# Two max layers of a graph network: tails worked in seven column sets, products of own rows beside the gathering of run ends, list rows stored four places at a time

## The chip, the cores and the metric

One core of one Trainium2 chip runs the whole program in one launch. The metric is device time in microseconds, the median of three executions. One more execution was recorded by the hardware profiler; it has its own time, and durations of single instructions come from it.

## The reference

A graph of 3125 nodes with 128 features and 103125 edges, sorted by destination. Two layers take for each node the maximum over its in-neighbours' rows, then two layers sum over in-neighbours with one weight matrix for each of 8 relations:

```python
def _sage_conv_max(x, src, dst, W_l, W_r, b, num_nodes):
    aggr = jax.ops.segment_max(x[src], dst, num_segments=num_nodes)
    out = aggr @ W_l + b + x @ W_r
    return out / jnp.maximum(jnp.linalg.norm(out, axis=-1, keepdims=True), 1e-12)

h = relu(layernorm(x)); h = relu(sage(h, W_l1, W_r1, b1)); h = relu(sage(h, W_l2, W_r2, b2))
x = x + h;              h = relu(layernorm(x))
# twice: h = relu(segment_sum(einsum('nd,rde->rne', h, W)[rel, src], dst) + h @ SW + b)
x = x + h
```

## The kernel before

The program is written by engine, with semaphores set by hand. An engine works its own instructions in the order in which they are written; DMAs are issued by SP (SyncE) and by POOL (GpSimd, the indirect ones), each from its own queue in order.

**Nodes and windows.** A tile is 128 nodes; 3125 nodes are 25 tiles (NT). The destinations are cut into 125 windows (NW) of 25 consecutive nodes (NB). DVE first sorts each window's edges (`pre_dve`): of the edges of one node into one tile the first two go into `V_d`, the rest go to a list of the window, up to 176 places (LCAP), in the order of destinations. A check at the end of this part sets a flag, for which all engines wait: when some limit is broken, the program runs its general branch (`general_...`) and not the fast one.

**A max layer** (`max_layer(l)` in each of `fast_sp`, `fast_act`, `fast_pe`, `fast_dve`, `leftovers(l)` in `fast_pool`). For 50 slabs (SLABS, two per tile) SP loads a row of `V_d` broadcast to 128 partitions into `v_ring` (4 slots), ScalarE or DVE turns it into one-hot columns in `hot_ring` (L1859, L1863, L2297), TensorE multiplies the tile's rows, kept as three bfloat16 parts in `h_parts`, with these columns (L1974), and DVE takes the maximum into `acc` (L2328) in two halves of 1564 columns. `acc` holds features by nodes. Beside it, POOL gathers the rows of the lists out of the table in DRAM, one place of all 125 windows at a time, into `ring` (four groups of 16 places, L1773), DVE scans them in place with a running maximum that starts anew where the destination changes (L2311, two after each half slab from `leftover_slab(g)` on), and SP stores each group of 16 places to `rows_d` (L1638), 10 slabs after the group's first.

**The tail of a max layer.** The last row of each destination's run holds its maximum. POOL waits for the stored groups and gathers these run ends, 25 DMAs (L1780, one for each of the 25 nodes of a window). TensorE transposes them (L1981) and DVE merges them into `acc` (L2342). Then TensorE forms for each tile `acc @ W_l + h @ W_r` (L1987, L1988), `hT` being the own rows with features on partitions, in sets of four tiles, one set to a PSUM bank (`QUADS`: six sets of 4 tiles and one of 1). DVE adds the bias (L2348), squares and sums all 25 tiles at once (L2351, L2352), ScalarE takes the root (L1817), DVE inverts and normalises (L2355, L2357 or L2360); in the second layer DVE goes on with the residual and the layer norm (L2362, L2191 to L2198). The new rows `h_m` are stored to the next table (L1608, L1609), split into three bfloat16 parts (L1821, L2203, L1827, L2205) and transposed again (L1928, L1824). SP issues the next layer's first loads behind the store of the table.

Behind the second max layer begin the two sum layers; SP loads `v2` for them (L1673) and DVE compares it with the lane number (L2380).

## Time and profile before

| | |
|---|---|
| median of 3 executions | 2159.81 us (2158.07 to 2160.25) |
| the profiled execution | 2161.88 us |
| its span, first to last instruction | 2159.9 us |
| busy, share of the span | PE 74%, PEld 54%, DVE 68%, ACT 49%, POOL 43% |
| chain that ended last, by engine | PE 45%, DVE 24%, issue 19%, POOL 6%, DMA 4% |
| granted TensorE clock, mean | 0.883 |
| preparation of the edges, up to the flag | to 181 us |
| first slab of the first max layer | 498 us |
| last maximum of the first max layer, first slab of the second | 747 us, 828 us |
| last maximum of the second max layer, first matmul of the sum layers | 1089 us, 1206 us |

PE is TensorE's matmul, PEld its weight load, DVE VectorE, ACT ScalarE, SPq SP's DMA queue. In a chain of waits each row is an instruction or transfer that the end of the program hangs on, followed back from the end. In a timeline the bracket behind a row tells how long the engine sat idle before it and what it waited for. "issue" is time in which the engine waited for nothing that the profile shows. A float32 matmul is two instructions.

### The profile page before, as it was taken

How to read it: one execution, taken by the hardware profiler on the slowest of the kernel's cores; microseconds unless marked ns; L12 is line 12 of the kernel's file. 1: busy time of each engine (PE TensorE's matmuls, PEld its weight loads, DVE VectorE, ACT ScalarE, POOL GpSimd, SP SyncE). 2: the span in 40 equal slices, each digit the busy share in tenths (PEclk: the TensorE clock that was granted, in tenths of full speed). 3: DMA queues.
4: the chain of work that ended last, by engine and by line, in shares of the span. 5: the costliest groups of instructions: out<-in, count | busy, mean ns of one | idle time of the engine just before them, and what ended most of it. 6: DMA issues, size and time to landing. Idle time of an engine off the chain costs nothing.

```text
span 2159.9 us, 43885 instructions
## 1 busy us (share of the span) xinstructions
PE 1600.7 (74%) x17157; PEld 1158.4 (54%) x17157; DVE 1459.8 (68%) x4115; ACT 1059.1 (49%) x1767; POOL 931.0 (43%) x956
## 2 busy tenths in 40 slices
PE   0001488647888736888823699999998699999998
PEld 0001488643444334444413577777776577777776
DVE  2996999916999737989927555555554555555554
ACT  0002100008787407767601566666666466666664
POOL 4000000007777135777440555555553555555553
PEclk9998555558999967999966799999999799999999
DMA  1001000027787307777510633333331533333332
GB/s 48 0 0 52 24 2 13 1 43 271 259 261 260 125 25 243 246 249 256 183 50 0 205 106 115 109 103 115 114 91 34 194 100 114 115 99 113 115 90 64
DMA packets 104487, 248.76 MB, mean 115 GB/s; under 512 B 34146, under 2 KB 64704, under 8 KB 101522
## 3 DMA queue, kind: packets, MB, share of 16 engines
q1 hardware_dynamic: 66816, 169.38, 21.9%
q0 software_dynamic: 37456, 76.49, 13.6%
q8 instruction: 137, 2.24, 0.4%
q14 instruction: 78, 0.64, 0.1%
HBM read 212.08 MB, written 33.72 MB: 114 GB/s over the span
## 4 chain that ended last, share of the span: by engine, by line
PE 45%; DVE 24%; issue 19%; POOL 6%; DMA 4%; ACT 1%; SPq 1%; DVEq 0%; POOLq 0%; ACTq 0%
PE ps L2024 19%; PE ps L2010 13%; DVE acc L2328 11%; PE ps L2034 6%; PE ps L2047 4%; POOL ring L1773 3%; DVE ring L2311 2%; POOL ends L1780 2%; DVE run_f L2093 1%; PE ps L1974 1%; DVE hot_ring L2297 1%; DMA rows<-ring 1%; DMA ring<-table,list_idx 1%; DVE add_f L2091 1%; POOL raw L1747 1%
## 5 line engine op out<-in xcount | busy, mean ns | idle before, releaser
L1890 ACT CAST R<-ps 128x384 bf16<-128x384 f32 x1500 | 598.1, 507 | 262.7 <-PE ps L2010 262.7
L1974 PE MATMUL ps<-hot_ring,h_parts 128*128 128x391 bf16 x2400 | 441.2, 335 | 94.0 <-DVE acc L2328 58.0
L2024 PE MATMUL ps<-M,R 128*128 128x200 bf16 x4500 | 431.1, 250 | 1.0 <-issue 1.0
L2024 PEld LDWEIGHTS ps<-M,R 128*128 128x128 bf16 x4500 | 374.2, 98 | 82.0 <-issue 78.5
L1773 POOL DMA_INDIRECT ring<-table,list_idx x352 | 353.4, 1004 | 149.9 <-issue 105.0
L1790 POOL DMA_INDIRECT RL<-table,lidx_t x250 | 237.0, 948 | 363.5 <-PE ps L2034 308.4
L1974 PEld LDWEIGHTS ps<-hot_ring,h_parts 128*128 128x128 bf16 x2400 | 223.9, 99 | 311.3 <-issue 121.4
L2405 DVE COPY S<-ps 128x200 f32<-128x200 f32 x250 | 91.8, 367 | 391.1 <-PE ps L2034 391.1
L2328 DVE TENSOR_TENSOR acc<-acc,ps 128x1564 f32<-128x1564 f32 x196 | 347.9, 1777 | 6.7 <-PE ps L1974 6.5
L2010 PE MATMUL ps<-h_parts,hot 128*32 128x384 bf16 x6000 | 293.2, 331 | 44.3 <-issue 22.9
L1793 POOL DMA_INDIRECT RL<-table,lidx_t x250 | 266.6, 1067 | 77.3 <-issue 77.3
L2388 DVE TENSOR_SCALAR M<-key_no,key_t 128x200 bf16<-128x200 bf16 x1500 | 293.3, 286 | 0.0
L1863 ACT ACTIVATE hot_ring<-dist,one_c 128x3128 bf16<-128x3128 bf16 x67 | 194.4, 2902 | 86.7 <-PE ps L1974 85.5
L1944 PE MATMUL ps<-hots 128*128 128x41 bf16 (+1 forms) x2000 | 175.1, 268 | 62.7 <-DVE hots L2246 62.7
L1859 ACT ACTIVATE dist<-v_ring,minus_lane 128x3128 bf16<-128x3128 bf16 x67 | 194.4, 2902 | 52.2 <-DMA v_ring<-V_d 46.7
L2010 PEld LDWEIGHTS ps<-h_parts,hot 128*32 128x32 bf16 x6000 | 139.3, 97 | 142.2 <-issue 85.2
L1944 PEld LDWEIGHTS ps<-hots 128*128 128x128 bf16 x2000 | 173.2, 150 | 64.6 <-DVE hots L2246 37.1
L2034 PE MATMUL ps<-M,RL 128*128 128x200 bf16 x1500 | 169.6, 249 | 0.0
L2311 DVE SCALAR_TENSOR_TENSOR ring<-ring,list_same 125x128 f32<-125x128 f32 x352 | 123.3, 350 | 14.5 <-DMA ring<-table,list_idx 8.2
L2034 PEld LDWEIGHTS ps<-M,RL 128*128 128x128 bf16 x1500 | 131.8, 98 | 0.0
L1912 PE MATMUL ps<-bad,ones 128*1 128x1 f32 x2 | 0.2, 164 | 168.2 <-DVE bad L2177 168.2
L1758 POOL MEMSET x<- 128x128 f32 x1 | 0.2, 204 | 281.1 <-DVEq L2288 281.1
(256 smaller groups left out, 1177.7 us busy)
## 6 DMA issues: line engine op xcount, KB each, us to landing
v_ring<-V_d SPq DMA_DIRECT2D x100, 781.2 KB, 6.7
v<-lane_d SPq DMA_DIRECT2D x62, 768.0 KB
rows<-ring SPq DMA_DIRECT2D x22, 1000.0 KB
RL<-table,lidx_t POOLq DMA_INDIRECT x500
ring<-table,list_idx POOLq DMA_INDIRECT x352
table<-h_parts SPq DMA_DIRECT2D x2, 2304.0 KB
table<-sum_st SPq DMA_DIRECT2D x1, 1536.0 KB
table<-h_m SPq DMA_DIRECT2D x1, 1536.0 KB
```

Of the source, the lines that this page charges most:

```text
L1773: pool.indirect_dma_start(out=ring[:, s, k, :], out_offset=None, in_=table[l], in_offset=bass.IndirectOffsetOnAxis(ap=list_idx[:, at:at + ...
L1790: pool.indirect_dma_start(out=RL[:, s, 0, :], out_offset=None, in_=table[2 + m], in_offset=bass.IndirectOffsetOnAxis(ap=lidx_t[:, 0, w:w + ...
L1793: pool.indirect_dma_start(out=RL[:, s, 1, :], out_offset=None, in_=table[2 + m], in_offset=bass.IndirectOffsetOnAxis(ap=lidx_t[:, 1, w:w + ...
L1859: act.activation(dist[:, :], v_ring[:, kk % VRING, :], ACT.Square, bias=minus_lane1[:, :]).then_inc(dist_ready, 1)
L1890: act.copy(R[:, n % RRING, :], ps[:, n % GRING, 0:3 * D]).then_inc(r_ready, 1)
L1944: mm = pe.matmul(ps[:, 4 * (sg % 2) + i, v * width:(v + 1) * width], buf[:, 0:P, c], buf[:, HI_ROWS:HI_ROWS + width, c], start=(j == 0), s ...
L1974: mm = pe.matmul(ps[:, 4 * half + n, 0:BANK_N], h_parts[:, i, part, :], hot_ring[:, kk % HRING, c:c + BANK_N], start=(part == 0), stop=(pa ...
L2010: mm = pe.matmul(ps[t * CAP:(t + 1) * CAP, n % GRING, 0:3 * D], hot2[:, ss % 3, c:c + CAP], h_parts[:, 4 * q + t, :, :].rearrange("p c d - ...
L2024: mm = pe.matmul(ps[:, 6, 0:NKEYS], R[:, n % RRING, part * D:(part + 1) * D], M[:, ww % MRING, q, :], start=(q == 0 and part == 0), stop=F ...
L2034: mm = pe.matmul(ps[:, 6, 0:NKEYS], RL[:, s, c, part * D:(part + 1) * D], M[:, ww % MRING, CHUNKS + c, :], start=False, stop=(c == 1 and p ...
L2328: dve.tensor_tensor(part, part, full, ALU.max).then_inc(acc_done, 1)
L2388: dve.tensor_scalar(M[:, ww % MRING, q, :], key_no[:, :], key_t[:, q, w:w + 1], None, ALU.is_equal)
```

## The change

- **List rows.** `rows_d` is laid out by pieces: four places (PIECE_ROWS) of all windows lie together, row 0 is the zero row. SP stores each piece by itself, the first of a group 7 slabs after the group's first slab, the others one slab later each. The gather of run end b waits only for the pieces that hold the first 6(b+1)+40 places, and reads only that part. DVE's preparation checks that no window's list is longer there, and works out the new row numbers.
- **Tail on TensorE.** The bias is now a product (ones by `b_max`, started in each bank), and with the own rows' products it is issued ahead of the products of `acc`, between the transposes of the run ends. The transposes use banks 6 and 7 in turn.
- **Tail on ScalarE and DVE.** All steps go by the seven sets, each engine's steps in a software pipeline: in round r, step s works set r - s. The squares are ScalarE's. The table is stored set by set. TensorE waits in the second layer for the parts of a set only when it comes to its slabs.

```diff
+    return 6 * (b + 1) + 40
...
+            def store_rows(l, piece):
+                g, j = piece // GROUP_PIECES, piece % GROUP_PIECES
+                s, r0 = ring_use(l, g)[0], PIECE_ROWS * j
+                rows = rows_d[l][1:1 + NW * LCAP, :].rearrange("(p w r) d -> p w r d", w=NW, r=PIECE_ROWS)
+                sp.wait_ge(scanned, LCAP * l + PIECE_ROWS * (piece + 1))
+                sp.dma_start(rows[piece], ring[0:NW, s, r0:r0 + PIECE_ROWS, :]).then_inc(rows_stored[s][j], 16)
...
-                    if stored < LGROUPS and leftover_slab(stored) + 10 <= k:
+                    while (stored < LGROUPS * GROUP_PIECES and
+                           leftover_slab(stored // GROUP_PIECES) + 7 + stored % GROUP_PIECES <= k):
                         store_rows(l, stored)
                         stored += 1
-                for g in range(stored, LGROUPS):
-                    store_rows(l, g)
+                for piece in range(stored, LGROUPS * GROUP_PIECES):
+                    store_rows(l, piece)
...
+                for q, i0, n in QUADS:
+                    sp.wait_ge(ready, done + q + 1)
+                    if q < 6:
+                        sp.dma_start(rows[:, i0:i0 + n, :], tile[:, i0:i0 + n, :]).then_inc(table_out[t], 16)
+                    else:
+                        sp.dma_start(table[t][FT * P:NODES, :], tile[0:rest_n, FT, :]).then_inc(table_out[t], 16)
...
-                for g in range(LGROUPS - LRING, LGROUPS):
-                    s, n = ring_use(l, g)
-                    pool.wait_ge(rows_stored[s], 16 * (n + 1))
                 for b in range(NB):
+                    need = pieces_for_end(b)
+                    for piece in range(pieces_for_end(b - 1) if b else 0, need):
+                        s, n = ring_use(l, piece // GROUP_PIECES)
+                        pool.wait_ge(rows_stored[s][piece % GROUP_PIECES], 16 * (n + 1))
                     pool.indirect_dma_start(
-                        out=ends[:, b, :], out_offset=None, in_=rows_d[l],
-                        in_offset=bass.IndirectOffsetOnAxis(ap=end_idx[:, b:b + 1], axis=0)).then_inc(end_in, 16)
+                        out=ends[:, b, :], out_offset=None, in_=rows_d[l][0:1 + need * PIECE_ROWS * NW, :],
+                        in_offset=bass.IndirectOffsetOnAxis(ap=end_idx[:, b:b + 1], axis=0)).then_inc(quad_in[b // 4], 16)
...
+                    stages = (square, norm_root, first_part, second_part, turned_quad)
+                else:
+                    stages = (square, norm_root, square_centred, spread_root, first_part, second_part, turned_quad)
+                for at in range(7 + len(stages) - 1):
+                    for lag in range(len(stages)):
+                        if 0 <= at - lag < 7:
+                            stages[lag](*QUADS[at - lag])
...
+                    if l and k % 8 == 0:
+                        pe.wait_ge(part2_quad, k // 8 + 1)
...
+                def self_product(q, i0, t):
+                    pe.matmul(ps[:, q, 0:t * P], ones[0:1, :], b_max[l][0:1, :].unsqueeze(1).broadcast_to([1, t, D]),
+                              start=True, stop=False)
+                    for i in range(t):
+                        pe.matmul(ps[:, q, i * P:(i + 1) * P], hT[:, (i0 + i) * P:(i0 + i + 1) * P], w_r[l][:, :],
+                                  start=False, stop=False)
+                def merged_product(q, i0, t):
+                    for i in range(t):
+                        mm = pe.matmul(ps[:, q, i * P:(i + 1) * P], acc[:, (i0 + i) * P:(i0 + i + 1) * P], w_l[l][:, :],
+                                       start=False, stop=(i == t - 1))
+                    mm.then_inc(o_full, 1)
+                def turn_ends(q, i0, t):
+                    if q >= 2:
+                        pe.wait_ge(merged, 7 * l + q - 1)
+                    pe.wait_ge(quad_in[q], 16 * t * (l + 1))
+                    for i in range(t):
+                        mm = pe.transpose(ps[:, 6 + q % 2, i * P:i * P + NW], ends[0:NW, i0 + i, :], ident[0:NW, 0:NW])
+                    mm.then_inc(ends_full, 1)
+
                 pe.wait_ge(acc_done, 2 * SLABS * (l + 1))
+                self_product(*QUADS[0])
+                turn_ends(*QUADS[0])
+                for q in range(1, 5):
+                    turn_ends(*QUADS[q])
+                    self_product(*QUADS[q])
+                self_product(*QUADS[5])
+                turn_ends(*QUADS[5])
+                turn_ends(*QUADS[6])
+                pe.wait_ge(merged, 7 * (l + 1))
+                for q in range(6):
+                    merged_product(*QUADS[q])
+                self_product(*QUADS[6])
+                merged_product(*QUADS[6])
                 for q, i0, t in QUADS:
+                    pe.wait_ge(h_quad, 7 * l + q + 1)
                     for i in range(t):
-                        mm = pe.transpose(ps[:, q, i * P:i * P + NW], ends[0:NW, i0 + i, :], ident[0:NW, 0:NW])
-                    mm.then_inc(ends_full, 1)
-                pe.wait_ge(merged, 7 * (l + 1))
-                for q, i0, t in QUADS:
-                    for i in range(t):
-                        cols = slice((i0 + i) * P, (i0 + i + 1) * P)
-                        pe.matmul(ps[:, q, i * P:(i + 1) * P], acc[:, cols], w_l[l][:, :], start=True, stop=False)
-                        mm = pe.matmul(ps[:, q, i * P:(i + 1) * P], hT[:, cols], w_r[l][:, :], start=False, stop=True)
-                    mm.then_inc(o_full, 1)
-                pe.wait_ge(o_done, 7 * (l + 1))
-                turn_h(l + 2, h_m)
+                        mm = pe.transpose(ps[:, q, i * P:(i + 1) * P], h_m[:, i0 + i, :], ident[:, :])
+                    mm.then_inc(hT_full, 1)
...
+            step(dve.tensor_scalar(gid_v[:, :], fw["b"][:, :], 0.0, None, ALU.max))
+            step(dve.scalar_tensor_tensor(out=add_f[:, :], in0=gid_v[:, :], scalar=-6.0, in1=order_f[:, :],
+                                          op0=ALU.mult, op1=ALU.add))
+            step(dve.tensor_reduce(bad[:, 8:9], add_f[:, :], AX.X, ALU.max))
...
+            step(dve.tensor_scalar(bad[:, 8:9], bad[:, 8:9], 40.0, None, ALU.is_gt))
+            step(dve.tensor_tensor(bad[:, 0:1], bad[:, 0:1], bad[:, 8:9], ALU.add))
...
-            step(dve.tensor_scalar(cnt_e[:, :], cnt_e[:, :], cnt_b[:, 0:1], list_base[:, :], ALU.subtract, ALU.add))
-            step(dve.tensor_tensor(cnt_e[:, :], cnt_e[:, :], cnt_h[:, :], ALU.mult))
-            dve.tensor_scalar(end_idx[:, :], cnt_e[:, :], float(NW * LCAP), None, ALU.add).then_inc(list_ready, 1)
+            in_piece, in_piece_i = lst_a[:, 0:NB], lst_a[:, NB:2 * NB].bitcast(I32)
+            step(dve.tensor_scalar(cnt_e[:, :], cnt_e[:, :], cnt_b[:, 0:1], -1.0, ALU.subtract, ALU.add))
+            step(dve.tensor_copy(in_piece_i, cnt_e[:, :]))
+            step(dve.tensor_scalar(in_piece_i, in_piece_i, PIECE_ROWS - 1, None, ALU.bitwise_and))
+            step(dve.tensor_copy(in_piece, in_piece_i))
+            step(dve.tensor_scalar(cnt_e[:, :], cnt_e[:, :], float(NW), list_base[:, :], ALU.mult, ALU.add))
+            step(dve.scalar_tensor_tensor(out=cnt_e[:, :], in0=in_piece, scalar=float(1 - NW), in1=cnt_e[:, :],
+                                          op0=ALU.mult, op1=ALU.add))
+            dve.tensor_tensor(end_idx[:, :], cnt_e[:, :], cnt_h[:, :], ALU.mult).then_inc(list_ready, 1)
...
+                def norm_sum(q, i0, n):
+                    dve.wait_ge(o_sq, 7 * l + q + 1)
+                    dve.tensor_reduce(st[:, 1, i0:i0 + n], rest_m[:, i0:i0 + n, :], AX.X, ALU.add).then_inc(o_sum, 1)
+
+                def normed(q, i0, n, target):
+                    dve.wait_ge(o_root, 7 * l + q + 1)
+                    step(dve.tensor_scalar(st[:, 3, i0:i0 + n], st[:, 2, i0:i0 + n], NORM_EPS, None, ALU.max))
+                    step(dve.reciprocal(st[:, 3, i0:i0 + n], st[:, 3, i0:i0 + n]))
+                    return dve.scalar_tensor_tensor(out=target[:, i0:i0 + n, :], in0=ps_quad(q, n), scalar=0.0,
+                                                    in1=quad_over(3, i0, n), op0=ALU.max, op1=ALU.mult)
+
+                def next_h(q, i0, n):
+                    normed(q, i0, n, h_m).then_inc(h_quad, 1)
+
+                def centred(q, i0, n):
+                    xs, cen = x2[:, i0:i0 + n, :], o_t[:, i0:i0 + n, :]
+                    step(normed(q, i0, n, o_t))
+                    step(dve.tensor_tensor(xs, xs, cen, ALU.add))
+                    step(dve.tensor_reduce(st[:, 0, i0:i0 + n], xs, AX.X, ALU.add))
+                    step(dve.tensor_scalar(st[:, 0, i0:i0 + n], st[:, 0, i0:i0 + n], -1.0 / D, None, ALU.mult))
+                    dve.tensor_tensor(cen, xs, quad_over(0, i0, n), ALU.add).then_inc(cen_quad, 1)
+
+                def variance(q, i0, n):
+                    dve.wait_ge(c_sq, q + 1)
+                    dve.tensor_reduce(st[:, 1, i0:i0 + n], rest_m[:, i0:i0 + n, :], AX.X, ALU.add).then_inc(c_sum, 1)
+
+                def layer_normed(q, i0, n):
+                    dve.wait_ge(c_root, q + 1)
+                    step(dve.reciprocal(st[:, 3, i0:i0 + n], st[:, 2, i0:i0 + n]))
+                    dve.scalar_tensor_tensor(out=h_m[:, i0:i0 + n, :], in0=o_t[:, i0:i0 + n, :], scalar=0.0,
+                                             in1=quad_over(3, i0, n), op0=ALU.max, op1=ALU.mult).then_inc(h_quad, 1)
+
+                def rest(q, i0, n):
+                    dve.wait_ge(part0_quad, 7 * l + q + 1)
+                    dve.tensor_tensor(rest_m[:, i0:i0 + n, :], h_m[:, i0:i0 + n, :], h_parts[:, i0:i0 + n, 0, :],
+                                      ALU.subtract).then_inc(rest_quad, 1)
+
+                def third_part(q, i0, n):
+                    dve.wait_ge(part1_quad, 7 * l + q + 1)
+                    dve.tensor_tensor(h_parts[:, i0:i0 + n, 2, :], rest_m[:, i0:i0 + n, :], h_parts[:, i0:i0 + n, 1, :],
+                                      ALU.subtract).then_inc(part2_quad, 1)
...
+                    stages = (norm_sum, next_h, rest, third_part)
                 else:
-                    step(dve.scalar_tensor_tensor(out=o_t[:, :, :], in0=o_t[:, :, :], scalar=0.0, in1=over(st[:, 3, :]),
-                                                  op0=ALU.max, op1=ALU.mult))
-                    step(dve.tensor_tensor(x2[:, :, :], x2[:, :, :], o_t[:, :, :], ALU.add))
-                    dve.wait_ge(table_out[1], 32)
-                    layer_norm(4, x2[:, :, :], o_t[:, :, :], rest_m[:, :, :], h_m[:, :, :])
-                dve.wait_ge(h_ready, l + 2)
-                split(l + 2, h_m[:, :, :], rest_m[:, :, :])
+                    dve.wait_ge(table_out[1], 112)
+                    stages = (norm_sum, centred, variance, layer_normed, rest, third_part)
```

TensorE, end of the first max layer, before (`ends` are the run ends, `acc` the maxima, `hT` the own rows):

```order
L1974 MATMUL ps<-hot_ring,h_parts 128x391 x1200
L1981 MATMUL ps<-ident,ends 128x125 x25
L1987 MATMUL ps<-w_l,acc 128x128
L1988 MATMUL ps<-w_r,hT 128x128
L1987 MATMUL ps<-w_l,acc 128x128
L1988 MATMUL ps<-w_r,hT 128x128
...
L1928 MATMUL ps<-ident,h_m 128x128 x25
```

The same place now (`b_max` is the bias):

```order
L2037 MATMUL ps<-hot_ring,h_parts 128x391 x1200
L2041 MATMUL ps<-b_max,ones 128x512
L2044 MATMUL ps<-w_r,hT 128x128 x4
L2058 MATMUL ps<-ident,ends 128x125 x8
L2041 MATMUL ps<-b_max,ones 128x512
L2044 MATMUL ps<-w_r,hT 128x128 x4
L2058 MATMUL ps<-ident,ends 128x125 x4
...
L2041 MATMUL ps<-b_max,ones 128x512
L2044 MATMUL ps<-w_r,hT 128x128 x4
L2058 MATMUL ps<-ident,ends 128x125 x5
L2049 MATMUL ps<-w_l,acc 128x128 x24
```

Own rows' products, 25 of them one by one between those of `acc` before, now stand ahead of all 25 of `acc`, with seven bias products and between the transposes.

DVE, tail of the second max layer, before (whole width of 3200 columns, 25 tiles):

```order
L2348 TENSOR_TENSOR o_t<-ps,b_max 128x128
L2351 TENSOR_TENSOR rest_m<-o_t 128x3200
L2352 TENSOR_REDUCE st<-rest_m 128x25
L2354 TENSOR_SCALAR st<-st 128x25
L2355 RECIPROCAL st<-st 128x25
L2360 SCALAR_TENSOR_TENSOR o_t<-o_t,st 128x3200
L2362 TENSOR_TENSOR x<-x,o_t 128x3200
L2191 TENSOR_REDUCE st<-x 128x25
L2192 TENSOR_SCALAR st<-st 128x25
L2193 TENSOR_TENSOR o_t<-x,st 128x3200
```

And now, from the fourth round on (`x` is the residual's tile):

```order
L2451 TENSOR_REDUCE st<-rest_m 128x4
L2455 TENSOR_SCALAR st<-st 128x4
L2456 RECIPROCAL st<-st 128x4
L2457 SCALAR_TENSOR_TENSOR o_t<-ps,st 128x512
L2466 TENSOR_TENSOR x<-x,o_t 128x512
L2467 TENSOR_REDUCE st<-x 128x4
L2468 TENSOR_SCALAR st<-st 128x4
L2469 TENSOR_TENSOR o_t<-x,st 128x512
L2473 TENSOR_REDUCE st<-rest_m 128x4
L2477 RECIPROCAL st<-st 128x4
L2478 SCALAR_TENSOR_TENSOR h_m<-o_t,st 128x512
L2451 TENSOR_REDUCE st<-rest_m 128x4
```

The bias and both squares have left DVE, and every step is a set of four tiles wide, with the small steps once a set.

SP, second half of the queue in a max layer, before (`rows` are the stored list rows, `v_ring` the slabs' loads):

```order
L1638 DMA rows<-ring 125x2048
L1647 DMA v_ring<-V_d 128x3125 x4
L1638 DMA rows<-ring 125x2048 x2
L1608 DMA table<-h_m 128x24x128
L1609 DMA table<-h_m 53x128
L1647 DMA v_ring<-V_d 128x3125 x14
```

And now:

```order
L1662 DMA v_ring<-V_d 128x3125
L1653 DMA rows<-ring 125x512
L1662 DMA v_ring<-V_d 128x3125
L1653 DMA rows<-ring 125x512 x5
L1679 DMA table<-h_m 128x4x128 x6
L1681 DMA table<-h_m 53x128
L1662 DMA v_ring<-V_d 128x3125 x11
L1653 DMA rows<-ring 125x512
L1662 DMA v_ring<-V_d 128x3125
L1653 DMA rows<-ring 125x512
L1662 DMA v_ring<-V_d 128x3125
L1653 DMA rows<-ring 125x512
L1662 DMA v_ring<-V_d 128x3125
```

One store of 16 places stood between each four loads; now one of 4 places stands between each two, and the table of `h_m` goes out in seven stores ahead of the next layer's loads.

## Rows read from the trace of the kernel before

**Rows 1.** Chain of waits, end of the first max layer (start us, us, what).

```profile
739.12 9.27 DMA rows<-ring
...
779.12 2.53 DMA ends<-rows,end_idx
```

**Rows 2.** Timeline, first layer's tail (start us, us, engine, line, what, idle before).

```profile
745.16 1.78 DVE L2328 TENSOR_TENSOR acc<-acc,ps 128x1564 f32<-128x1564 f32 x1 [0.23 <-PE ps L1974]
...
749.15 0.94 POOL L1780 DMA_INDIRECT ends<-rows,end_idx  x1 [40.18 <-DMA rows<-ring]
...
792.92 0.69 DVE L2348 TENSOR_TENSOR o_t<-ps,b_max 128x512 f32<-128x512 f32 x1 [3.70 <-PE ps L1988]
...
793.09 0.39 PE L1987 MATMUL ps<-w_l,acc 128*128 128x128 f32 x2
...
801.80 0.39 PE L1988 MATMUL ps<-w_r,hT 128*128 128x128 f32 x2
...
817.93 51.68 SPq L1647 DMA_DIRECT2D v_ring<-V_d  x14
...
822.82 0.94 POOL L1773 DMA_INDIRECT ring<-table,list_idx  x1 [42.76 <-DMA table<-h_m]
...
826.88 1.03 DVE L2297 TENSOR_SCALAR hot_ring<-v_ring,lane 128x3128 bf16<-128x3128 bf16 x1
...
828.16 10.78 PE L1974 MATMUL ps<-hot_ring,h_parts 128*128 128x391 bf16 x48 [8.39 <-DVE hot_ring L2297]
```

**Rows 3.** Timeline, second layer's tail and start of the sum layers.

```profile
1086.95 1.78 DVE L2328 TENSOR_TENSOR acc<-acc,ps 128x1564 f32<-128x1564 f32 x1 [0.23 <-PE ps L1974]
...
1090.95 0.94 POOL L1780 DMA_INDIRECT ends<-rows,end_idx  x1 [36.76 <-DMA rows<-ring]
...
1188.72 3.49 DVE L2205 TENSOR_TENSOR h_parts<-rest_m,h_parts 128x3200 bf16<-128x3200 f32 x1 [2.92 <-ACT h_parts L1827]
...
1196.77 3.21 SPq L1673 DMA_DIRECT2D v<-lane_d  x2
...
1205.28 1.02 DVE L2380 TENSOR_SCALAR hot<-v,lane 128x3072 bf16<-128x3072 bf16 x1 [13.06 <-DMA v<-lane_d]
...
1206.45 1.47 PE L2010 MATMUL ps<-h_parts,hot 128*32 128x384 bf16 x16 [21.42 <-DVE hot L2380]
```

**Rows 4.** Busy time in stretches (PE, PEld, DVE, ACT, POOL), clock, DMA share, GB/s.

```profile
740.00:747.00 7.00, 4.88 (x29) 2.49 (x26) 6.07 (x4) 0.00 (x0) 0.00 (x0) 1.00 0.31 125
...
814.00:820.00 6.00, 5.57 (x25) 5.20 (x25) 3.00 (x2) 4.80 (x5) 0.00 (x0) 0.52 0.84 238
```

**Rows 5.** Groups by form, 560 to 1450 us (busy us, mean ns, idle before).

```profile
L2047 PE MATMUL ps<-S,w_rel 128*128 128x400 f32 x64 | 22.6, 506 | 0.0
...
L2342 DVE TENSOR_TENSOR acc<-acc,ps 128x500 f32<-128x500 f32 x12 | 12.1, 1148 | 71.9 <-PE ps L1981 71.9
...
L1824 ACT COPY hT<-ps 128x512 f32<-128x512 f32 x12 | 6.2, 589 | 0.0
...
L2348 DVE TENSOR_TENSOR o_t<-ps,b_max 128x512 f32<-128x512 f32 x12 | 8.3, 692 | 19.6 <-PE ps L1988 19.6
...
L2351 DVE TENSOR_TENSOR rest_m<-o_t 128x3200 f32<-128x3200 f32 x2 | 7.0, 3491 | 0.1
...
L2355 DVE RECIPROCAL st<-st 128x25 f32<-128x25 f32 x2 | 0.6, 314 | 0.1
```

**Rows 6.** Groups by form, DVE, 40 to 480 us.

```profile
L2164 DVE SCALAR_TENSOR_TENSOR order_f<-tile_i,nth 128x1024 f32<-128x1024 int32 x1 | 1.2, 1227 | 0.0
...
L2156 DVE TENSOR_SCALAR w_b<-b_f 128x1024 bf16<-128x1024 bf16 x1 | 0.4, 427 | 0.0
```

**Rows 7.** Waits: SP's queue, 480 to 712 us; DVE, 820 to 1089 us.

```profile
SPq L1638 <- DVE ring L2311: 2.2, 3, 0.7
...
DVE ring L2311 <- DMA ring<-table,list_idx: 8.2, 4, 4.8
```

**Rows 8.** DMA issues on the page (count, KB each, us to landing).

```profile
v_ring<-V_d SPq DMA_DIRECT2D x100, 781.2 KB, 6.7
```

108 lines of the change are left out of this document (63 added, 45 removed).

## The prediction

> **What bounds the kernel now.** I read the profile in four views. First the chain of waits around the end of the first max layer [rows 1]: after the last scanned rows are stored (739.12, landing 9.27 us later) the chain goes through POOL's 25 gathers of run ends, and the last of these, issued at 779.12, lands 2.53 us later. Then the timeline of that stretch [rows 2]: DVE's last maximum of a slab ends at 746.94 (745.16 + 1.78), and TensorE starts the first slab of the next layer at 828.16. So 81.2 us lie between two layers in which no slab is worked on. POOL's first gather starts at 749.15 after 40.18 us of idling: from 709 to 749 it waited for transfers of rows, and the 24 steps to 779.12 took 1.25 us each. The same view at the end of the second layer [rows 3]: last maximum 1088.73, last DVE step of the tail 1192.21 (103.5 us), and the sum layers begin at 1206.45 (14.2 us more). Together 199 us in which TensorE, the engine that carries most of the chain, is nearly idle. Last, the clock [rows 4], single costs [rows 5, 6], two waits and a transfer [rows 7, 8]. Everything after 1206.45 (953 us) isn't touched by the change.
>
> **Part 1, the preparation grows.** DVE gets three operations over 1024 elements: a maximum with zero (0.43, as the bfloat16 row of 0.427), a multiply-add and a maximum over the row (1.23 each, as the row of 1227 ns) and two operations on one element (0.2 each; a reciprocal of 25 columns takes 0.314 [rows 5]) [rows 6]. With a few hundredths between dependent steps: 3.4 us. They lie ahead of the flag for which all engines wait, so nothing hides them. The new index arithmetic has seven steps of 25 columns instead of three: four more at up to 0.31 [rows 5], taken at 0.25 with their gaps: 1.0 us, in DVE's own chain too. Sum **+4.4 us**.
>
> **Part 2, run ends.** A gather of run end b now asks only for the first 6(b+1)+40 list rows, stored in pieces of four. POOL is through with its row gathers at 709 in the first layer (749.15 less 40.18) and at 1054 in the second (1090.95 less 36.76) [rows 2, 3], 38 and 35 us ahead of the last maximum. By the code DVE scans four rows per slab, so about 26 of 176 are missing at 709; the gathers for b up to 16 can go at once, one after another at 1.25 us. The last three need the last piece, scanned by 739.1. A piece is a quarter of the 1000 KB that land in 9.27 us, bounds 2.5 (a gather) and 9.27, taken at 4.3: landed at 743.4, three gathers 3.8, landing 2.5: all ends are in at about 749.7, against 781.65 now (779.12 + 2.53). TensorE asks for the last ones only at about 760 (part 3): they are off the path, with 10 us to spare, and even a piece at 9.27 us wouldn't show. What is late next is TensorE's own work.
>
> **Part 3, products of own rows ahead of the merges.** At 746.94 all banks are free. TensorE works six sets of a bias product (one row against 512 columns) and four own-row products, with 25 transposes of run ends between. Own products: 793.09 to 801.80 holds 39 steps, 0.223 each, at full clock [rows 2]. Bias: a float32 product is two instructions, and 64 of 400 columns are busy for 22.6 us, hence 0.71 a product and 0.90 at 512 columns [rows 5]. Transposes: 25 in 5.57 us at 0.52 of the clock [rows 4], half of that, 2.8, at the higher one. Sum 6 x (0.90 + 0.89) + 2.8 = 13.5, done at 760.7. Merges of 1.15 us run beside it, the last two end at 762.4; the first four merged products take 0.9: first set ready at 763.3. DVE takes up the first set at 792.92 now [rows 2], so this point moves by 29.6 us in each layer.
>
> **Part 4, tails in seven sets.** From there DVE is the bound. A 512-column operation takes 0.69, a 3200-column one 3.49 [rows 5]: cutting costs 6.25 x 0.69 = 4.3 against 3.5 if the fixed 0.16 counts in full. But the merges show 12 x 1.148 = 13.8 us of operations in 12.1 us busy, and ScalarE's copies 12 x 0.589 in 6.2: independent operations overlap by about 0.15. I therefore take 0.55 to 0.69 per step, small ones 0.2.
> The Trainium skill (VectorE: DVE Perf Modes, section "The TRN2 errata — SBUF-src ops pay a fixed extra latency per instruction") says each small operation pays a fixed time, measured there near 150 cycles. By that alone the rounds would be at their upper ends below and the sum 5 us higher; the 0.16 us agrees with it, the overlapped rows say it isn't paid in full.
> First layer, per set: sum of squares, two small steps, normalise, rest, third part: 2.6 overlapped, 3.3 not, taken 2.9. ScalarE's five steps (square, root, two casts, copy) make 2.2 to 2.8 at 0.589 and 0.2, just below. Six sets and a small one (1.4): 18.8, and about 1 us of waits at start and end. With the first square at 764.0 the tail ends at 783.8, and the last h is written 2.5 us earlier, at 781.3. SP stores that set (0.5 us) and then issues the next layer's first load, which is now 8.9 us from usable (817.93 to 826.88 [rows 2]); without 1.5 MB of table in flight I take 8.5. Then DVE's comparison and TensorE's start, 1.3: the first slab starts at 791.6 instead of 828.16: **-36.6 us**. That load, not the last part of h, is what comes last.
> Inside the second layer DVE waited 8.2 us for gathered rows [rows 7], because POOL sets the pace (822.82 to 1054.19 for 11 groups, 21.0 each). POOL starts when the table has landed, 3.5 us after the last h, so its lead over the first slab grows from 5.3 to about 6.6: **-1.3 us**.
> Second layer, per set: nine wide steps (two squares have gone to ScalarE, the bias to TensorE) and four small: 6.3 to 7.1, taken 6.6; six of them and 3.0 for the small set are 42.6. The tail is 16.4 to the first set, 0.6 for its square, 42.6, and 1 of waits: 60.6 instead of 103.5: **-42.9 us**.
> From there to the sum layers: SP has stored six of seven sets of the table, so 0.5 us for the last, 8.2 for the load (now 8.5, 1196.77 to 1205.28 [rows 3]), 1.2 for comparison and start: 9.9 instead of 14.2: **-4.3 us**.
>
> **Sum.** 4.4 - 36.6 - 1.3 - 42.9 - 4.3 = -80.7 us. The profiled execution took 2161.88 (span 2159.9 and 2.0 around it); the median is 2.1 lower, 2159.81. So 2081.2 for such an execution, **2079 us** as a median.
>
> **Rivals.**
> (a) TensorE falls to its lower clock in part 3, since between the layers' matmuls and the sets there are short waits. For: after the long idle of now it works at 0.52 of full [rows 4]. Against: at 740 to 747, with 4.88 of 7 us busy, the granted clock is 1.00 [rows 4], and part 3 starts right behind. Price: 13.5 + 0.9 once more in each layer, 28.8 us: 2108. The Trainium skill (TensorE: Matmul & The Clock Gate, section "What's actually happening") says throttled is the resting state and activity releases it; by that the clock holds here. Chance 0.06.
> (b) The gathers don't start early, because a piece on which b = 0 depends is issued late behind loads on SP. Then 25 x 1.25 = 31.2 us follow the last piece: ends in at 777, first set at about 780.5 instead of 763.3, 17 us in each layer: 2113. Against: pieces come no later in SP's order than the groups did. Chance 0.05.
> (c) Slower than before: SP waits for the scan ahead of every piece, 88 times instead of 22, and behind it stand the broadcast loads of the slabs. A slot is reloaded once in four slabs of 5.2 us (828.16 to 1088.73 for 50); 6.7 us to landing [rows 8] leave 14, and ScalarE's two steps over 3128 columns, at the rate of its 512-column copy (0.51 us overlapped, so 3.1 each), leave 8. From loads late by 8 us on, each further 4 us cost 1 us a slab, 100 us in all; the gain of 81 us is used up at loads 11.2 us late, and at 12 the time is 2179. Against: the stores now wait 2.2 us in all within a layer's slabs [rows 7], and each piece has the same distance to its rows. Chance 0.03. A milder form, loads now and then late by some us beyond the room, gives 2090 to 2100; chance 0.08.
> (d) The change doesn't do what it says: a window whose list runs ahead of 6b+40 would send the program into its general branch. Counted from the reference's inputs, the largest lead is 27. Chance nearly 0, in the 0.01 below.
>
> **How the numbers follow.** Forecast 0.77, (a) 0.06, (b) 0.05, (c) 0.11, rest 0.01. The forecast's own spread: rounds at 2.6 and 6.3 (-3.6), loads landing in 6.7 us [rows 8] (-3.3 for both) and no waits (-2) give 2070; rounds at 3.3 and 7.1 (+5.4), waits twice as long (+2) and the list part (+2) give 2089. To hold 8 in 10 I take in the milder form of (c): 2068 to 2096. A change under 0.2% (4.3 us) can't be told from none. Faster 0.96, same 0.01, slower 0.03.
>
> **What will show it.** Right, if in the profile after: the first gather of run ends starts about 40 us ahead of the last maximum of its layer and not after it; TensorE's own-row products start within 0.5 us of that maximum and the first merged product about 15.5 us later, all at clock 1.00; the tail from last maximum to next slab is 45 us (first) and to the last third part 61 us (second); the first load of the second layer is what its first comparison waits for; DVE idles under 3 us in the second tail. Wrong, if idle of DVE in the tails is put down to ScalarE by 5 us or more (the rounds then don't overlap), if TensorE waits for run ends, if slabs take longer than 5.2 us, or if ScalarE loads tables between its squares and roots.

## The result, and the profile after

| | before | changed kernel |
|---|---|---|
| median (range, executions) | 2160.03 us (2158.07 to 2160.82, 4) | 2088.16 us (2080.53 to 2107.47, 4) |
| profiled execution, its span | 2161.88, 2159.9 us | 2094.42, 2092.7 us |
| granted TensorE clock, by execution | 0.883 (the profiled one) | 0.897 (profiled), 0.891, 0.905, 0.904 |

The ratio is 0.9682, with a 95% interval of 0.961 to 0.9754. The kernel became 72 us faster, 9 us less than the 81 us forecast. The spread stands out as much: 27 us between four executions, where before shows 3. The slowest of the four, 2107.47, has the lowest clock, the fastest, 2080.53, the highest.

By stages, each read between two rows of the timelines, the span shrank by 67.2 us (the columns before and after are us; "tail" is from the last maximum on):

| stage | before | after | change | forecast |
|---|---|---|---|---|
| up to the last maximum of the first layer | 746.9 | 750.3 | +3.3 | +4.4 |
| first tail, to the next layer's first slab | 81.2 | 50.6 | -30.6 | -36.6 |
| second layer, first slab to last maximum | 260.6 | 261.6 | +1.0 | -1.3 |
| second tail, to the last third part | 103.5 | 69.6 | -33.9 | -42.9 |
| from there to the first matmul of the sum layers | 14.2 | 8.8 | -5.4 | -4.3 |
| the rest | 953.5 | 951.9 | -1.6 | 0 |

On the page after, these lines say how large the kernel is and what its loads and pieces are (the second answers to [rows 8]):

```profile
span 2092.7 us, 44239 instructions
...
v_ring<-V_d SPq DMA_DIRECT2D x100, 781.2 KB, 7.1
...
rows<-ring SPq DMA_DIRECT2D x88, 250.0 KB
```

The timeline of the first tail after answers to [rows 2]:

```profile
712.57 1.42 POOL L1805 DMA_INDIRECT ends<-rows,end_idx  x1 [0.30 <-issue]
...
748.49 1.78 DVE L2428 TENSOR_TENSOR acc<-acc,ps 128x1564 f32<-128x1564 f32 x1 [0.23 <-PE ps L2037]
749.28 0.94 POOL L1805 DMA_INDIRECT ends<-rows,end_idx  x1 [0.30 <-issue]
750.33 1.12 PE L2041 MATMUL ps<-b_max,ones 1*128 1x512 f32 x2 [1.88 <-DVE acc L2428]
751.38 1.91 PE L2044 MATMUL ps<-w_r,hT 128*128 128x128 f32 x8
...
755.98 1.16 PE L2044 MATMUL ps<-w_r,hT 128*128 128x128 f32 x8
...
758.61 2.08 PE L2044 MATMUL ps<-w_r,hT 128*128 128x128 f32 x8
...
776.67 5.62 PE L2049 MATMUL ps<-w_l,acc 128*128 128x128 f32 x48 [1.26 <-DVE acc L2442]
777.87 0.60 ACT L1894 ACTIVATE rest_m<-ps 128x512 f32<-128x512 f32 x1 [39.92 <-PE ps L2049]
...
794.44 0.29 DVE L2457 SCALAR_TENSOR_TENSOR h_m<-ps,st 128x128 f32<-128x128 f32 x1
...
795.04 5.92 SPq L1662 DMA_DIRECT2D v_ring<-V_d  x5
...
797.92 0.94 POOL L1797 DMA_INDIRECT ring<-table,list_idx  x1 [47.69 <-DMA table<-h_m]
...
799.58 1.03 DVE L2397 TENSOR_SCALAR hot_ring<-v_ring,lane 128x3128 bf16<-128x3128 bf16 x1 [2.59 <-DMA v_ring<-V_d]
800.88 2.45 PE L2037 MATMUL ps<-hot_ring,h_parts 128*128 128x391 bf16 x7 [5.61 <-DVE hot_ring L2397]
```

The gathers of run ends start 37.7 us ahead of the last maximum's end (750.27) and the last is issued at 749.28, so they are off the path as forecast. TensorE starts its own-row work 0.06 us after that maximum. But the first merged product comes at 776.67, 26.3 us later, where 15.5 were forecast. The rows in between show how: one set's eight own-row instructions take 1.91 us at 751.38, 1.16 us at 755.98 and 2.08 us from 758.61 on. The busy times and clocks of that stretch (columns as in [rows 4]), and of the same work in the second layer:

```profile
747.00:751.00 4.00, 2.12 (x11) 0.93 (x9) 3.04 (x2) 0.00 (x0) 2.62 (x3) 1.00 0.12 38
751.00:758.00 7.00, 7.00 (x33) 5.17 (x32) 2.45 (x3) 0.00 (x0) 0.00 (x0) 0.76 0.03 8
758.00:777.00 19.00, 17.74 (x56) 11.37 (x54) 4.25 (x5) 0.00 (x0) 0.00 (x0) 0.55 0.00 1
777.00:783.00 6.00, 6.00 (x53) 5.76 (x52) 4.16 (x10) 3.49 (x9) 0.00 (x0) 1.00 0.15 43
...
1062.50:1069.00 6.50, 6.47 (x34) 4.01 (x34) 2.86 (x3) 0.00 (x0) 0.08 (x1) 1.00 0.03 10
1069.00:1087.00 18.00, 16.99 (x52) 11.04 (x51) 3.59 (x5) 0.00 (x0) 0.00 (x0) 0.53 0.00 0
```

The last number but two is the granted clock. TensorE is busy nearly without a gap, 17.74 of 19 us, and is granted 0.55 of full: most of the stretch goes by at the lower of its two levels (1.2 of 2.4 GHz). In the first layer's merged products, from 777 on, it is back at 1.00. A first, shorter fall lies in the stretch before, 751 to 758 at 0.76: it is the one in which the first set took 1.91 us, and it came right after TensorE had waited 1.88 us for the last maximum.

Two waits of after complete the picture, SP's for the scan inside the second layer (800 to 1040 us) and DVE's there (the answers to [rows 7]; columns: total us, times, longest):

```profile
SPq L1653 <- DVE ring L2411: 21.4, 17, 8.0
...
DVE ring L2411 <- DMA ring<-table,list_idx: 8.9, 8, 2.5
```

The pieces do make SP wait (21.4 us, up to 8.0 at a time; 8.8 us from 480 to 712 in the first layer, where it was 2.2 before), but a slab still takes 261.6 / 50 = 5.23 us against 5.2 before.

### The profile page after: what moved, and what is told of

It is laid out like the page before. It is cut to its first block, busy times and chain, and to the rows that moved or that the text cites. A ratio compares the mean times of both kernels' runs of the same rounds, so it can differ in the third digit from the quotient of the medians.

```text
span 2092.7 us, 44239 instructions
## 1 busy us (share of the span) xinstructions
PE 1620.3 (77%) x17185; PEld 1159.2 (55%) x17185; DVE 1458.1 (70%) x4221; ACT 1076.7 (51%) x1830; POOL 931.5 (45%) x956
## 4 chain that ended last, share of the span: by engine, by line
PE 48%; DVE 23%; issue 19%; POOL 6%; DMA 3%; ACT 1%; SPq 0%; DVEq 0%; POOLq 0%; ACTq 0%
PE ps L2112 20%; PE ps L2098 13%; DVE acc L2428 10%; PE ps L2122 6%; POOL ring L1797 5%; PE ps L2135 4%; DVE ring L2411 2%; DVE run_f L2181 1%; PE ps L2037 1%; DMA ring<-table,list_idx 1%; PE ps L2044 1%; PE ps L2041 1%; DVE hot_ring L2397 1%; DVE add_f L2179 1%; POOL raw L1770 1%
## 6 DMA issues: line engine op xcount, KB each, us to landing
v_ring<-V_d SPq DMA_DIRECT2D x100, 781.2 KB, 7.1
```

## The experiments

All medians are in us; "ratio" is to the kernel before, measured beside it, with its 95% interval. The same kernel again, the bias products over 128 rows, the late run ends by themselves and the loads ahead of the stores were measured as one group (before: 2160.61, 11 executions), the other four as a second (before: 2161.5, 9 executions). In this section the changed kernel is called after.

### The same kernel again

No edit. It asks whether the spread belongs to the kernel, and what goes with it.

> The changed kernel once more, to see how its time and TensorE's mean clock go together over many executions. Theory A (the clock): the spread of 2080.5 to 2107.5 us is TensorE's clock in the two tails. In the profiled execution it granted 0.55 of full speed from 758 to 777 us, after TensorE had been at 1.00 at 747 to 751, and the own-row products with transposes took 26.3 us instead of 15.5. Then times and mean clocks lie on one line, the fastest near 2078 to 2082 us at 0.904 or more. Rival B (transfers): the spread comes from DMA landing; then time and clock are not ordered alike.

Measured: 2101.45 (2081.3 to 2107.53, 6 executions), ratio 0.9717 (0.9684 to 0.975). Time and granted clock of the six: 2081.3 at 0.903, 2088.65 at 0.901, 2099.96 at 0.894, 2102.93 at 0.894, 2103.98 at 0.893, 2107.53 at 0.891. The spread is the kernel's own, and the lower the clock, the longer the time. Before had 5.1 us between its 11 executions in the same group. The profiled execution (2088.65) has the fall whole in one layer and in part in the other, by its stretches and its TensorE timeline in the second:

```profile
760.00:777.50 17.50, 16.25 (x51) 10.49 (x50) 3.53 (x4) 0.00 (x0) 0.00 (x0) 0.54 0.00 1
...
1070.00:1082.00 12.00, 10.75 (x56) 7.57 (x55) 3.58 (x4) 0.00 (x0) 0.00 (x0) 0.86 0.00 0
...
1070.96 1.12 PE L2041 MATMUL ps<-b_max,ones 1*128 1x512 f32 x2
...
1073.53 1.12 PE L2041 MATMUL ps<-b_max,ones 1*128 1x512 f32 x2
1074.58 1.16 PE L2044 MATMUL ps<-w_r,hT 128*128 128x128 f32 x8
1075.67 1.19 PE L2041 MATMUL ps<-b_max,ones 1*128 1x512 f32 x2
1076.79 2.07 PE L2044 MATMUL ps<-w_r,hT 128*128 128x128 f32 x8
```

The same work at the same place: in the second layer the clock fell only for the last set, and the first square came 19.6 us after the last maximum (1062.77 to 1082.35) instead of 26. When the clock falls differs from one execution to the next, and the time with it.

### Bias products over 128 rows instead of one

In after, each set begins with the only product of this stretch that has one row: a row of ones against the bias. Here its stationary side is the identity and its moving side the bias on all 128 partitions. The sums, the number of columns and all other instructions stay; the weights of this product grow from one row to 128 with it.

```diff
-pe.matmul(ps[:, q, 0:t * P], ones[0:1, :], b_max[l][0:1, :].unsqueeze(1).broadcast_to([1, t, D]),
+pe.matmul(ps[:, q, 0:t * P], ident[:, :], b_max[l][:, :].unsqueeze(1).broadcast_to([P, t, D]),
```

> One edit: the bias product takes the identity as weights over all 128 rows of the bias tile, instead of one row of ones by one row of bias; the same columns and the same result. Theory A1: the single-row bias products go ahead of the fall of the clock; with full rows TensorE stays at full speed from the last slab to the merged products, 15.5 us instead of 26.3 (first layer) and 24.8 (second), so about 20 us less than the profiled execution of the changed kernel: near 2073 us, with a narrow spread. Rival A2: any float32 work with transposes between lets the clock fall; then it falls at the same place and the time stays at 2080 to 2107 us.

Measured: 2075.31 (2074.73 to 2078.56, 5 executions), ratio 0.961 (0.9598 to 0.9623), all clocks 0.904 to 0.905. Its stretches and timeline:

```profile
751.00:758.00 7.00, 6.94 (x33) 5.56 (x34) 2.31 (x4) 0.00 (x0) 0.00 (x0) 0.76 0.04 11
758.00:767.50 9.50, 8.18 (x53) 6.23 (x51) 4.57 (x5) 0.00 (x0) 0.00 (x0) 1.00 0.01 2
...
1060.00:1069.00 9.00, 7.65 (x52) 5.98 (x51) 3.60 (x4) 0.00 (x0) 0.00 (x0) 1.00 0.00 0
...
751.06 1.12 PE L2041 MATMUL ps<-b_max,ident 128*128 128x512 f32 x2 [1.87 <-DVE acc L2428]
...
759.80 1.03 PE L2041 MATMUL ps<-b_max,ident 128*128 128x512 f32 x2
...
761.98 1.03 PE L2041 MATMUL ps<-b_max,ident 128*128 128x512 f32 x2
...
764.60 1.05 PE L2044 MATMUL ps<-w_r,hT 128*128 128x128 f32 x8
...
767.53 3.73 PE L2049 MATMUL ps<-w_l,acc 128*128 128x128 f32 x31 [1.34 <-DVE acc L2442]
```

The clock stays at 1.00 from 758 on, a set's own products take 1.05 us to the end, and the stretch from the first bias product to the first merged one is 16.5 us instead of 26.3. The spread shrinks from 26 us to 4, the median by 26 against after in the same group and by 13 against after's first four executions.

The long fall is gone, the short one isn't: from 751 to 758 the clock is 0.76 here as in after, again behind a wait of 1.87 us for the last maximum. So the short fall doesn't need one-row products. In the second layer, behind the same wait, it didn't come. From the end of the last maximum to the first square the mean granted clock is 0.90 and 1.00 in the two tails here, and 1.00 in both without the rounds (below); with one-row products and early run ends (after, the same kernel again, the loads ahead of the stores) it is 0.51 to 0.91 in six tails.

The edit also does something that isn't the clock. In the same kernel again one bias product starts 2.57 us behind the one before it (1070.96 to 1073.53), here 2.18 us (759.80 to 761.98), with the same twelve further instructions between and the clock at its upper level both times. At five such steps in each layer that is an estimated 2 us a layer. Two tails with nearly the same mean clock agree: 19.6 us to the first square at 0.91 with one-row products, 17.7 at 0.90 without. So of the 26 us about 4 are the longer sets and the rest is the clock. It also fits that the fastest executions of the changed kernel (2080.53 and 2081.3, clocks 0.905 and 0.903) stay 5 to 6 us above this one at the same clock.

That the one-row products are the cause of the missing gain is thus shown by taking them out. What in a one-row product does it isn't shown; other numbers of rows weren't tried.

### Run ends late

Every gather of run ends waits for the whole list, as before the change; the rest stays as in after.

```diff
-    return min(LCAP // PIECE_ROWS, -(-end_limit(b) // PIECE_ROWS))
+    return LCAP // PIECE_ROWS
```

> One part undone: the gather of run end 0 waits for all 44 pieces, as the groups were waited for before; the pieces, tails and products stay. If the early gathers are worth what the sum says, the last run end lands 25 x 1.25 + 2.5 us behind the last piece, at about 778 us in the first layer, the merges end near 781 and the first set is ready at about 783: 10 us a layer later than in the profiled execution of the changed kernel (26.3 us of own-row work hides a part), 20 us in all. Rival: TensorE's own-row products hide the gathers wholly, then the same time as the changed kernel within 5 us.

Measured: 2115.83 (2113.76 to 2116.27, 4 executions), ratio 0.9795 (0.9781 to 0.9809), clocks 0.889 to 0.891. Between the profiled executions the first tail is 60.5 us against 50.6, the second 79.4 against 69.6: 20 us in all, as the times differ (2113.76 against 2094.42). Its chain of waits at the first tail (start, us, what):

```profile
754.21 0.95 POOL ends L1805
755.46 2.48 DMA ends<-rows,end_idx
757.98 1.09 PE ps L2058 x4
759.08 2.00 PE ps L2041 x2
761.08 2.01 PE ps L2044 x8
```

The chain leaves the gathers after the eighth: from there it goes over TensorE, whose products take double. So this run doesn't price the gathers, since the low clock covers a part of them. The medians of the group are only 14 us apart (2101.45 for after), since after's executions differ in clock. The next run prices them.

### Run ends late, with bias products over 128 rows

Both edits together.

> Full-row bias products and, as in the run before it of that name, run ends gathered only behind the last piece. With TensorE at full speed the price of late gathers is clean: the 25 gathers start at 747 and end at about 780 in the first layer, TensorE transposes a set as it lands (5 us a set), the merges end at about 782 instead of 767.5 and the first set is ready near 783: 14 us a layer against full-row bias alone, 28 in all: 2103 us. Rival: own-row products hide most of it (they hid 6 to 8 us in the execution with the fallen clock), then under 10 us a layer, at most 2095.

Measured: 2104.54 (2102.5 to 2105.93, 4 executions), ratio 0.9737 (0.9723 to 0.9752). Against the kernel with 128-row bias products alone (from the other group; before differs by 0.9 us between the two) that is 29.2 us more, near the 28 expected. Between the profiled executions it is 13.8 in the first tail (54.5 against 40.7) and 16.0 in the second (75.7 against 59.7). The chain of waits goes over the gathers to the last but one, and the mean clock of the stretch is 0.78, with TensorE waiting for gathers in between (last row, columns as in [rows 4]):

```profile
749.02 0.94 POOL ends L1805
...
777.73 2.53 DMA ends<-rows,end_idx
...
752.00:783.00 31.00, 19.81 (x89) 14.12 (x90) 7.07 (x8) 0.00 (x0) 21.21 (x23) 0.78 0.19 51
```

In the first tail the clock is 1.00 again when the last of them land, so the low stretch lies behind the gathers. In the second the chain leaves them at 1090.45 and ends over products that are in part at the low clock, which makes some of its 16.0. So the early gathers are worth about 29 us with 128-row bias products, and 20 between the two profiled executions with one-row products.

### The next layer's first loads ahead of the stores

In after, SP issues the second layer's first four slab loads behind the stores of h. Here they come first.

```diff
+            for k in range(VRING):
+                load_slab(1, k)
             store_quads(1, ...)
```

> One edit: SP issues the first four broadcast loads of the second max layer ahead of the seven stores of the table instead of behind them. Theory L (the load comes last): the first slab of the second layer starts when the last h is turned, near 797.5 instead of 800.9 us, and the whole ends 3 us earlier. Rival P (POOL sets the pace of the second layer): its row gathers begin behind the last store as before, DVE waits for rows that much longer (8.9 us now, then 12), and the last maximum of the second layer and the end of the kernel stay within 1 us.

Measured: 2093.51 (2081.42 to 2102.45, 5 executions), ratio 0.9673 (0.9652 to 0.9693), clocks 0.894 to 0.902: inside after's range, and with 21 us between its executions the median can't show 3 us. The intervals can. Its timeline at the start of the second layer:

```profile
803.69 1.03 DVE L2403 TENSOR_SCALAR hot_ring<-v_ring,lane 128x3128 bf16<-128x3128 bf16 x1
...
804.18 1.36 POOL L1803 DMA_INDIRECT ring<-table,list_idx  x1 [51.30 <-DMA table<-h_m]
...
804.97 7.19 PE L2043 MATMUL ps<-hot_ring,h_parts 128*128 128x391 bf16 x26 [2.93 <-DVE hot_ring L2403]
```

The comparison no longer waits, and the first slab stands 0.8 us behind POOL's first gather instead of 3.0. But the layer then takes 263.5 us instead of 261.6. From POOL's first gather of the second layer's rows to the last maximum it is 264.3 here, 264.6 in after and 263.6 to 264.8 in all forms of the changed kernel but the one without rounds: POOL's gathers set the end of the layer, and a slab that starts earlier only waits for them later. The load is what the first slab waits for in after, and its removal brings next to nothing: from the last h to the second layer's last maximum it is 267.0 us against 267.7.

### Without the rounds

The bias products have 128 rows; the seven sets stay, but each step runs over all sets before the next step begins, on DVE and ScalarE alike.

```diff
-for at in range(7 + len(stages) - 1):
-    for lag in range(len(stages)):
-        if 0 <= at - lag < 7:
-            stages[lag](*QUADS[at - lag])
+for stage in stages:
+    for quad in QUADS:
+        stage(*quad)
```

> Full-row bias products; ScalarE and DVE work the tails by steps (one step for all seven sets, then the next) instead of by rounds. If the gain of the tails is the division into sets as such with ScalarE taking the squares, the last h of the first layer comes 2 us earlier (7 sums, then 7 normalisings, 14.5 us behind the first square instead of 16.9), the turned copies on ScalarE 4 us later, and the whole is within 5 us of 2075. Rival: the rounds are what hides ScalarE's steps; then each step waits for the engine before it, and the tails lose 8 us or more.

Measured: 2079.35 (2077.8 to 2081.32, 4 executions), ratio 0.9627 (0.9612 to 0.9642), which is 4 us more than with rounds, at intervals of the ratio that overlap; the profiled executions are 2.5 us apart. The first tail is even shorter (37.5 us against 40.7), but 1.7 us of that lie ahead of the first square (16.1 against 17.7 us), where this execution has no fall of the clock. The layer behind it, counted from POOL's first gather, is longer (266.7 against 264.6), the second tail too (60.8 against 59.7), and from the last third part to the sum layers it takes 11.5 us instead of 8.6, since the last stage now comes in one piece. So the order of the rounds carries little, at most some 4 us beside the 64.5 by which the two tails became shorter in after. What the division into sets, the squares on ScalarE and the bias on TensorE are worth each isn't shown: no run undoes them.

### Own products last

The bias products have 128 rows. All transposes of run ends come first, TensorE then waits for the merges, and each set's own products stand directly ahead of its merged ones.

```diff
-self_product(*QUADS[0])
-turn_ends(*QUADS[0])
-for q in range(1, 5):
+for q in range(7):
     turn_ends(*QUADS[q])
-    self_product(*QUADS[q])
-self_product(*QUADS[5])
...
 pe.wait_ge(merged, 7 * (l + 1))
-for q in range(6):
+for q in range(7):
+    self_product(*QUADS[q])
     merged_product(*QUADS[q])
...
```

> Full-row bias products; the own rows' and bias products of a set stand right ahead of its merged products again, behind the merges. Theory S (own products ahead of the merges cost time, since the gathers are over): the run ends are in at about 752 us, transposes and merges take 8.5 us, and the first set is ready 13 us behind the last maximum instead of 17.7; sets then come every 2.7 us, which DVE's rounds of 2.4 to 2.8 barely feel in the first layer: 8 us less in all, 2067. Rival R (they hide work that else is late): the first set comes earlier, but TensorE's 2.7 us a set hold DVE up; then 2072 to 2078.

Measured: 2074.51 (2072.3 to 2076.23, 5 executions), ratio 0.9601 (0.9587 to 0.9614). That is 0.8 us below the kernel it starts from, at intervals of the ratio that overlap (0.9598 to 0.9623 there), and 7 us above what the better case promised. What own products ahead of the merges, one of the ideas of the change, are worth by themselves this run can't say, since a low clock comes with it. The first square comes 12.7 us after the last maximum instead of 17.7, but the first tail is only 0.5 us shorter (40.2) and the second 2.8 (56.9). Its stretch and timeline tell why:

```profile
750.00:765.00 15.00, 11.04 (x46) 7.76 (x46) 8.41 (x8) 0.39 (x1) 1.75 (x2) 0.66 0.06 14
...
756.21 2.10 PE L2058 MATMUL ps<-ident,ends 125*128 125x125 f32 x8 [0.22 <-DVE acc L2435]
...
759.81 2.08 PE L2041 MATMUL ps<-b_max,ident 128*128 128x512 f32 x2 [0.83 <-DVE acc L2435]
```

With two banks for the transposes, TensorE now waits for DVE's merges, and the mean clock is 0.66 with 11.04 of 15 us busy, though no one-row product is left: the bias product takes 2.08 us at 759.81. A low clock thus also appears without one-row products, in a stretch with waits. The rest of the earlier start is lost behind it; that a set now needs both its own and its merged products ahead of DVE's round is the likely reason, which this run doesn't separate.

### Transposes into six banks, two sets of own products ahead

This follows from the last one. The bias products have 128 rows; the transposes use six banks instead of two, so that only the last waits for a merge; the own products of the first set go between them, those of the second directly behind, and the rest stand ahead of their merged ones; in the first layer the turning of the first h sets comes in between the last sets' products.

```diff
-                    if q >= 2:
-                        pe.wait_ge(merged, 7 * l + q - 1)
+                    if q == 6:
+                        pe.wait_ge(merged, 7 * l + 1)
...
-                        mm = pe.transpose(ps[:, 6 + q % 2, i * P:i * P + NW], ends[0:NW, i0 + i, :], ident[0:NW, 0:NW])
+                        mm = pe.transpose(ps[:, 2 + q % 6, i * P:i * P + NW], ends[0:NW, i0 + i, :], ident[0:NW, 0:NW])
...
+                for q in range(5):
+                    turn_ends(*QUADS[q])
+                self_product(*QUADS[0])
+                turn_ends(*QUADS[5])
+                turn_ends(*QUADS[6])
+                self_product(*QUADS[1])
                 pe.wait_ge(merged, 7 * (l + 1))
...
+                for q in range(7):
+                    if q >= 2:
+                        self_product(*QUADS[q])
                     merged_product(*QUADS[q])
...
```

> Full-row bias products; transposes of run ends into six different banks, so that they don't wait for merges; own products of two sets only beside the merges, those of the others right ahead of their merged products; in the first layer the first turned sets between them. By theory S DVE's seven merges (7 us) and one merged set (0.9) are all that lies ahead of the first square: about 9.7 us behind the last maximum instead of 17.7, 8 us a layer: 2059 to 2062. Rival R: TensorE's sets hold DVE up and half of it is lost: 2068.

Measured: 2061.97 (2059.42 to 2062.98, 5 executions), ratio 0.9542 (0.9529 to 0.9555), clocks 0.906 to 0.909. Its timeline:

```profile
749.76 3.53 PE L2058 MATMUL ps<-ident,ends 125*128 125x125 f32 x20 [1.88 <-DVE acc L2433]
750.52 5.14 DVE L2447 TENSOR_TENSOR acc<-acc,ps 128x500 f32<-128x500 f32 x5 [0.81 <-PE ps L2058]
...
756.01 1.38 DVE L2447 TENSOR_TENSOR acc<-acc,ps 128x500 f32<-128x500 f32 x2 [0.35 <-PE ps L2058]
...
758.76 0.60 ACT L1894 ACTIVATE rest_m<-ps 128x512 f32<-128x512 f32 x1 [21.42 <-PE ps L2049]
```

The seven merges run nearly in one piece from 750.52 to 757.39, with 0.35 us of waiting, and the first square comes 9.1 us after the last maximum (8.6 in the second layer) instead of 27.6 in after. The tails take 33.7 and 52.2 us. This kernel beats both: 99.5 us under before in the same group, and 26 us under the changed kernel's 2088.16. The short fall of the clock is in its first tail too (mean 0.88 from 750 to 764). What the six banks and what the new order bring of its 12.5 us over the kernel with own products last isn't separated.

## Why the prediction missed by 9 us, point by point

**The step that failed** is in part 3: "13.5 us", for products and transposes at full clock. In the profiled execution the first square ended 28.2 us after the last maximum in the first layer and 26.6 in the second, where 17.1 and 17.0 were forecast: 20.7 us too much together. Two things stand behind it. With 128-row bias products the first square comes 9.9 us earlier in each layer, 19.8 together. An estimated 4 of these (2.57 against 2.18 us a set, at the same clock) are the products themselves; the forecast took 1.79 us for a bias product with a set's own products; with 128 rows they take 1.76 (763.73 to 765.49 there), with one row 2.14 (1073.53 to 1075.67 in the same kernel again). The other 16 are the clock. The argument against rival (a) was that at 740 to 747 the clock is 1.00 with TensorE busy in 4.88 of 7 us [rows 4] and part 3 starts right behind. It does, and the clock was still 1.00 at 747 to 751. It fell for a short time right behind that and for a long time from 758 on, with TensorE busier than that. The clock of the stretch ahead didn't carry over. The Trainium skill (TensorE: Matmul & The Clock Gate, section "What's actually happening") says that throttled is the resting state and activity releases it; by that the clock should have held. Here 17.74 of 19 us of busy time went with 0.55, so the trace doesn't agree, and the measurement decides.

**Rival (a)** is thus what happened in most executions, to a varying degree. Its cause, the short waits, fits the short fall behind the wait for the last maximum, which comes with 128-row products too; the long one goes with the one-row products. More waits lowered the clock with 128-row products as well, to means of 0.66 and 0.78 (own products last, late run ends), so short waits and one-row products both stand before a low clock here. Its price was 28.8 us, for all of the stretch at the low level: 2108. The worst executions are 2107.47 and 2107.53, the best 2080.53 and 2081.3, close to the forecast's 2079. Its chance of 0.06 was the mistake, and it was luck that the median of the first four executions, 2088.16, lies within 2068 to 2096: the median of the six later ones is 2101.45, and five of all ten lie at 2099.96 to 2107.53. With 128-row products the kernel takes 2075.3, 4 us under the forecast.

**Part 1**, the preparation: +3.3 us for +4.4.

**Part 2**, the run ends: the last one is issued at 749.28 and, with the 2.5 us to landing of [rows 1], in at about 751.8, for 749.7 forecast, and nothing waits for it. Two waits for pieces remain among the gathers, 2.0 and 3.9 us, off the path. That the early gathers are worth 29 us with 128-row bias products fits rival (b), which put 34 us on losing them.

**Part 4**, the tails. From the end of the first square to the last h it took 16.3 us for 17.3, to the last third part 43.0 for 43.6: the rounds cost a little less than was taken between the bounds. (The lower bound of 6.3 us a set in the second layer doesn't follow from its terms: nine steps of 0.55 and four of 0.2 make 5.75.) The Trainium skill (VectorE: DVE Perf Modes, section "The TRN2 errata — SBUF-src ops pay a fixed extra latency per instruction") would by itself have put the rounds 5 us higher; they came in just below the values taken. DVE waits 2.0 us in all in the second tail, for ScalarE's first square, where under 3 were forecast.

**The load behind the first tail** was sized wrong the other way. It was issued at 795.04 and usable at 799.58, 4.5 us for the 8.5 taken; the stated lower bound was 6.7 [rows 8]. The 8.9 us of before were misread from [rows 2]: DVE's comparison at 826.88 has no wait in its bracket, because DVE was busy with the third part up to then:

```profile
823.47 3.49 DVE L2205 TENSOR_TENSOR h_parts<-rest_m,h_parts 128x3200 bf16<-128x3200 f32 x1 [2.92 <-ACT h_parts L1827]
```

The trace of before has that load landed 6.5 us after its issue. In after the first slab comes 6.1 us behind the last h instead of 10.3.

**Inside the second layer** -1.3 was forecast and +1.0 came, and this has the same root. POOL's lead over the first slab didn't grow from 5.3 to 6.6 but shrank to 3.0 us, because the slab started early. From POOL's first gather to the last maximum it is 265.9 before and 264.6 after: POOL sets the end. The run with the loads first shows that the load's gain is handed back in the layer.

**Start of the sum layers**: 8.8 us for 9.9. **The rest** was taken as unchanged and is 1.6 us shorter; why isn't known.

**Rival (c)**, SP late for its loads: SP waits for the scan 21.4 us in the second layer's stretch where it was 2.2 us before in the first [rows 7], yet slabs stay at 5.23 us. Its milder form, 2090 to 2100, covers some of the measured times, but by their clock and not for its reason. **Rival (d)** didn't come up.

In sum, for the profiled execution, against the forecast's terms: +20.7 for TensorE's stretch and the first square in both tails, -1.6 for the rounds, -4.2 for the load and +2.3 for what the second layer handed back, -1.1 each for the preparation and the start of the sum layers, -1.6 for the rest. That is 13.4, the difference between -80.7 and -67.2 but for rounding.

## What to carry to other kernels

Where work is moved into a stretch of its own on TensorE, look at which shapes stand in it, and read the granted clock and one repeated group's duration afterwards: with bias products of one row each set took 2.57 us instead of 2.18 at the upper clock, and most executions had long falls of the clock; the slowest took 32 us more than with 128 rows (2107.5 against 2075.3). Look also at whether a row's bracket shows a wait before taking the time up to it as a transfer's: 8.9 us of before held only 6.5 of the load. A spread that grows from 3 to 27 us with the clock going along is a finding, not noise; the median of a few executions hides it. And where one engine sets the pace of a layer (POOL's gathers here), an earlier start of another is handed back: measure from the pacing engine's first step to the layer's end.
